# The second gate made in heads 3 to 7, GpSimd's zero points one head sooner, and the second layer's high part taken straight from PSUM

### What is the reference?

```python
x = L0_attn_x                                         # (8, 512, 512), one batch row per core
mod = (_silu(L0_c) @ L0_wmod).reshape(8, 6, 1, -1)
sa, ca, ga, sb, cb, gb = (mod[:, i] for i in range(6))
ga = (2 * (ga >= 0) - 1) * jnp.maximum(jnp.abs(ga), 0.25)
gb = (2 * (gb >= 0) - 1) * jnp.maximum(jnp.abs(gb), 0.25)
h = _layernorm(x) * (1 + ca) + sa
x = x + ga * attention(h)     # 8 heads of 64: softmax(q k^T / sqrt(8)) v, then @ Wo + bo
h = _layernorm(x) * (1 + cb) + sb
gate = silu(h @ ((wq_gate - 128) * s_gate[:, None]).T)      # 1408 hidden, int32 weights of 0 to 63
up = h @ ((wq_up - 128) * s_up[:, None]).T
x = x + gb * ((gate * up) @ ((wq_down - 128) * s_down[:, None]).T)
```

### What does the change do?

The columns of the three late modulations are made in heads 3 (two of them) and 4 instead of 3, 4 and 5, and VectorE copies them at the end of head 4 instead of head 6. GpSimd makes the second gate in head 5 instead of 7, and its diagonal too, which VectorE made after the last head. TensorE's product of the diagonal with ones moves into head 6, ScalarE's copy of it into head 7. GpSimd's four zero points move from heads 5, 6, 7 and behind to heads 4 to 7, its additions of the bias from heads 2, 5 and behind to heads 2, 3, 6 and 7. ScalarE's look at tile 4 leaves head 7; the looks of the feed-forward come after pieces 3, 4 and 5, and ScalarE's zero points begin after piece 6 instead of 4. The second flag is turned by TensorE after piece 7 instead of 6. In the second layer, `h2_hi` is computed from PSUM with scale and bias, ahead of `h32b`, and no longer copied from it; `h2_lo` now waits for both.

```diff
--- before.py
+++ after.py
@@ -378,6 +378,7 @@
 
 
         FILL = {0: (2, 1), 1: (3, 0), 2: (3, 1)}
+        LATE_AT = {3: (0, 1), 4: (2,)}
         SPREAD = [4 * 16, 6 * 16]
 
         @block.sync
@@ -723,10 +724,16 @@
 
                     pe.wait_ge(gate_done, 1)
                     fill(1, range(0, 12))
-                if 3 <= h < 3 + len(MODS_LATE):
+                if h == 3:
 
                     pe.wait_ge(pj_done, 2 * PAIRS)
-                    mod_columns(MODS_LATE, PJ, h - 3)
+                for n in LATE_AT.get(h, ()):
+                    mod_columns(MODS_LATE, PJ, n)
+                if h == H - 2:
+
+                    pe.wait_ge(gate_step, 6)
+                    pe.wait_ge(mod_col, 4)
+                    gate_rows(1, PJ)
                 if h > 1:
                     fill(h, range(6, 12))
                 pv(h, 0)
@@ -763,7 +770,6 @@
             flag_turn(0)
             output(0, (3,))
             output(1, (3,))
-            gate_rows(1, PJ)
             output(2, (1, 2, 3))
 
             pe.wait_ge(gate_done, 2)
@@ -839,7 +845,7 @@
                         turn_half(1)
                     if what == "up":
                         gate_up(i, general)
-                        if i == FIRST_OF_SECOND - 2:
+                        if i == FIRST_OF_SECOND - 1:
 
                             pe.wait_ge(g32_done, piece_before(FIRST_OF_SECOND))
                             flag_turn(1)
@@ -986,10 +992,9 @@
             v_his(3)
 
 
-            LOOK_AT = {2: (0,), 3: (1,), 4: (2,), 5: (3,), 7: (4,)}
-            LOOK_PIECES = {EARLY - 1: MT - 2, EARLY: MT - 1}
-            ZERO_PIECES = {EARLY: EARLY, EARLY + 1: EARLY + 1, EARLY + 2: EARLY + 2, EARLY + 3: EARLY + 3,
-                           FIRST_OF_SECOND: EARLY + 4, FIRST_OF_SECOND + 1: EARLY + 5, FIRST_OF_SECOND + 2: EARLY + 6}
+            LOOK_AT = {2: (0,), 3: (1,), 4: (2,), 5: (3,)}
+            LOOK_PIECES = {3: MT - 3, 4: MT - 2, 5: MT - 1}
+            ZERO_PIECES = {FIRST_OF_SECOND - 2 + n: EARLY + n for n in range(MT - EARLY)}
             for h in range(H):
                 if h < H - 1:
                     exps(h + 1, 0)
@@ -1005,6 +1010,9 @@
                 if h == 1:
                     act.wait_ge(gate_mm, 1)
                     act.activation(gate_a[:, :], PJ, ACT.Copy).then_inc(gate_done, 1)
+                if h == H - 1:
+                    act.wait_ge(gate_mm, 2)
+                    act.activation(gate_b[:, :], PJ, ACT.Copy).then_inc(gate_done, 1)
                 weights_hi(h, 2)
                 weights_hi(h, 3)
                 if h == H - 1:
@@ -1019,8 +1027,8 @@
                     proj_hi(*FILL[h])
             lower_half(H - 1)
             result_hi(PAIRS - 1)
+            look(EARLY)
             look(EARLY + 1)
-            look(EARLY + 2)
 
             def take_x1():
 
@@ -1039,7 +1047,6 @@
             def modulate2(half):
 
                 bank = NORM2_BANKS[half][0]
-                act.wait_ge(norm2_turned, 2 * half + 1)
                 if half:
 
                     act.wait_ge(h2_lo_done[0], KT // 2)
@@ -1049,21 +1056,21 @@
 
             def second_hi(half):
 
+                bank = NORM2_BANKS[half][0]
+                act.wait_ge(norm2_turned, 2 * half + 1)
                 for f in range(KT // 2):
-                    act.wait_ge(h2_32_done[0], KT // 2 * half + f + 1)
-                    act.activation(h2_hi[:, f, half * HALF:(half + 1) * HALF], h32b[:, f, :], ACT.Copy)\
+                    act.activation(h2_hi[:, f, half * HALF:(half + 1) * HALF], bank[:, f * HALF:(f + 1) * HALF],
+                                   ACT.Identity, bias=modc[:, SB, f:f + 1], scale=modc[:, CB, f:f + 1])\
                         .then_inc(h2_hi_done[0], 1)
 
 
-            act.wait_ge(gate_mm, 2)
-            act.activation(gate_b[:, :], PJ, ACT.Copy).then_inc(gate_done, 1)
             take_x1()
             act.wait_ge(mod_col, 4)
             normalise_odd(0)
+            second_hi(0)
             modulate2(0)
-            second_hi(0)
+            look(EARLY + 2)
             look(EARLY + 3)
-            look(EARLY + 4)
             act.wait_ge(scales_ready, 2)
             for i, (m, t0, t1) in enumerate(PIECES):
                 act.wait_ge(unit_ready, i + 1)
@@ -1073,9 +1080,9 @@
                 if i == 0:
                     normalise_odd(1)
                 if i == 1:
+                    second_hi(1)
+                if i == 2:
                     modulate2(1)
-                if i == 2:
-                    second_hi(1)
                 act.wait_ge(g32_done, i + 1)
                 if piece_before(i) is not None:
 
@@ -1258,14 +1265,11 @@
                     dve.tensor_scalar(modc[:, kind, :], PJ[:, n * KT:(n + 1) * KT], float(kind == CB), None, ALU.add)\
                         .then_inc(gate_step if kind == GB else mod_col, 1)
 
-            def diagonal(g):
-                dve.wait_ge(gate_step, 12 if g else 5)
-                if g:
-
-                    dve.wait_ge(gate_mm, 1)
+            def diagonal():
+                dve.wait_ge(gate_step, 5)
                 for f in range(KT):
                     d = dve.tensor_scalar(gate_diag[:, f * P:(f + 1) * P], ident[:, :],
-                                          gate_col[:, g, f:f + 1], None, ALU.mult)
+                                          gate_col[:, 0, f:f + 1], None, ALU.mult)
                 d.then_inc(diag_done, 1)
 
             dve.wait_ge(mod_mm, 1)
@@ -1330,15 +1334,14 @@
                 if h + 2 < H:
                     row_maxima(h + 2, 2)
                 if h == 0:
-                    diagonal(0)
+                    diagonal()
                 if h in FILL:
                     proj_lo(*FILL[h])
                 if h == 3:
                     split_lo(3, 0)
-                if h == H - 2:
+                if h == 4:
                     late_mods()
             group_look(0)
-            diagonal(1)
             join_halves(H - 1)
 
             dve.wait_ge(ahi_done, PAIRS)
@@ -1379,19 +1382,23 @@
             def modulate2(half):
 
                 bank = NORM2_BANKS[half][1]
+                if half:
+
+                    dve.wait_ge(h2_lo_done[1], KT // 2)
+                for n in range(KT // 2):
+                    f = KT // 2 + n
+                    dve.tensor_scalar(h32b[:, f, :], bank[:, n * HALF:(n + 1) * HALF], modc[:, CB, f:f + 1],
+                                      modc[:, SB, f:f + 1], ALU.mult, ALU.add).then_inc(h2_32_done[1], 1)
+
+            def second_hi(half):
+
+                bank = NORM2_BANKS[half][1]
                 dve.wait_ge(norm2_turned, 2 * half + 2)
                 dve.wait_ge(mod_col, 4)
                 for n in range(KT // 2):
                     f = KT // 2 + n
-                    dve.tensor_scalar(h32b[:, f, :], bank[:, n * HALF:(n + 1) * HALF], modc[:, CB, f:f + 1],
-                                      modc[:, SB, f:f + 1], ALU.mult, ALU.add).then_inc(h2_32_done[1], 1)
-
-            def second_hi(half):
-
-                for n in range(KT // 2):
-                    f = KT // 2 + n
-                    dve.wait_ge(h2_32_done[1], KT // 2 * half + n + 1)
-                    dve.tensor_copy(h2_hi[:, f, half * HALF:(half + 1) * HALF], h32b[:, f, :])\
+                    dve.tensor_scalar(h2_hi[:, f, half * HALF:(half + 1) * HALF], bank[:, n * HALF:(n + 1) * HALF],
+                                      modc[:, CB, f:f + 1], modc[:, SB, f:f + 1], ALU.mult, ALU.add)\
                         .then_inc(h2_hi_done[1], 1)
 
             def second_lo(half):
@@ -1400,6 +1407,7 @@
                 for n in range(KT // 2):
                     f = KT // 2 + n
                     dve.wait_ge(h2_hi_done[1], KT // 2 * half + n + 1)
+                    dve.wait_ge(h2_32_done[1], KT // 2 * half + n + 1)
                     dve.tensor_tensor(h2_lo[:, f, ts], h32b[:, f, :], h2_hi[:, f, ts].bitcast(F32),
                                       ALU.subtract).then_inc(h2_lo_done[1], 1)
 
@@ -1475,9 +1483,8 @@
                     gated(i)
                     if i == 2:
                         second_lo(1)
-                    if i == FIRST_OF_SECOND - 4:
+                    if i == FIRST_OF_SECOND - 2:
                         group_look(1)
-                    if i == FIRST_OF_SECOND - 3:
                         group_flag(1)
 
             def rest_of_results():
@@ -1572,6 +1579,13 @@
                 pool.wait_ge(gate_step, 11)
                 pool.tensor_tensor(gate_col[:, 1, :], gate_col[:, 1, :], gate_abs[:, 1, :], ALU.mult)\
                     .then_inc(gate_step, 1)
+                pool.wait_ge(gate_step, 12)
+
+                pool.wait_ge(gate_mm, 1)
+                for f in range(KT):
+                    d = pool.tensor_scalar(gate_diag[:, f * P:(f + 1) * P], ident[:, :],
+                                           gate_col[:, 1, f:f + 1], 1.0, ALU.mult, ALU.mult)
+                d.then_inc(diag_done, 1)
 
             def zero_point(m):
 
```

(27 more changed lines are left out.)

### What does the profiler show before the change?

How to read it: one execution, slowest core, us unless ns; L and a number is a source line. 1 busy time by engine, 2 the same in 40 slices (tenths; PEclk the granted TensorE clock), 3 DMA queues, 4 the chain that set the end, 5 groups by cost and what they waited for, 6 DMA issues and landing times.

```text
span 204.5 us, 2784 instructions; the slowest of 8 cores (199.6 to 204.5 us)
## 1 busy us (share of the span) xinstructions
PE 184.8 (90%) x994; PEld 153.9 (75%) x994; DVE 142.2 (70%) x251; ACT 119.7 (59%) x222; POOL 84.1 (41%) x83
## 2 busy tenths in 40 slices
PE   6949879999999999898899986999999999999950
PEld 6939768888888788576576764789998788889930
DVE  1687598687789969499797797888635454435491
ACT  3000758875276868999999638666576655423300
POOL 5259520659034797677697980221100000000050
PEclk9985969999999999999999999999999999999997
DMA  4999999331376469569995000000000000000014
GB/s 93 287 319 338 330 309 287 99 77 30 75 184 255 109 196 306 163 170 303 281 349 234 0 3 0 3 0 0 3 0 2 0 3 0 0 0 0 3 54 160
DMA packets 10898, 25.68 MB, mean 126 GB/s; under 512 B 1280, under 2 KB 1280, under 8 KB 10880
## 3 DMA queue, kind: packets, MB, share of 16 engines
q1 hardware_dynamic: 10880, 25.45, 40.7%
HBM read 20.47 MB, written 1.05 MB: 105 GB/s over the span
## 4 chain that ended last, share of the span: by engine, by line
PE 54%; DVE 19%; ACT 14%; issue 4%; DMA 4%; POOL 1%; SPq 1%; DVEq 0%; ACTq 0%
PE banks L803 11%; PE banks L502 11%; PE banks L578 5%; PE banks L552 5%; DMA wmod_stage<-wmod 4%; PE banks L822 3%; PE banks L828 3%; ACT square_out L948 3%; PE banks L538 3%; PE banks L539 2%; ACT pr L910 2%; ACT w_ff L955 2%; DVE gate_diag L1267 2%; PE banks L561 2%; PE banks L512 2%
## 5 line engine op out<-in xcount | busy, mean ns | idle before, releaser
L1528 POOL TENSOR_TENSOR pr<-pr,rinv 128x512 f32<-128x512 f32 x30 | 32.1, 1093 | 19.6 <-DVE rinv L1197 19.4
L803 PE MATMUL banks<-h_lo,w_ff 128*128 128x256 f32 (+1 forms) x136 | 26.2, 315 | 0.4 <-DVE h_lo L1403 0.4
L803 PE MATMUL banks<-h_hi,w_ff 128*128 128x256 f32 (+1 forms) x136 | 26.2, 315 | 0.1
L910 ACT ACTIVATE pr<-banks,negmax 128x512 f32<-128x512 f32 x32 | 22.0, 696 | 3.3 <-DVE negmax L1192 3.2
L1638 POOL TENSOR_TENSOR xr<-xr,t 128x512 f32<-128x512 f32 x2 | 2.6, 1334 | 51.8 <-DVE t L1440 51.8
L1201 DVE TENSOR_TENSOR pt_lo<-banks,pt_hi 128x512 fp32r<-128x512 f32 x32 | 20.9, 683 | 4.3 <-ACT pt_hi L916 4.3
L803 PEld LDWEIGHTS banks<-h_hi,w_ff 128*128 128x128 f32 x136 | 21.0, 190 | 2.8 <-issue 0.5
L803 PEld LDWEIGHTS banks<-h_lo,w_ff 128*128 128x128 f32 x136 | 20.7, 190 | 2.2 <-DVE h_lo L1403 0.6
L916 ACT ACTIVATE pt_hi<-banks 128x512 fp32r<-128x512 f32 x32 | 18.8, 607 | 5.1 <-PE banks L552 5.1
L1449 DVE SCALAR_TENSOR_TENSOR a_sb<-tanh_sb,banks 128x256 f32<-128x256 f32 (+1 forms) x17 | 8.5, 499 | 18.3 <-ACT tanh_sb L1070 17.8
L552 PEld LDWEIGHTS banks<-ident,pr 128*128 128x128 f32 x128 | 14.3, 140 | 6.9 <-DVE pt_lo L1201 5.1
(11 more groups left out here) (151 smaller groups left out, 408.8 us busy)
## 6 DMA issues: line engine op xcount, KB each, us to landing
w_raw<-w_ffn SPq DMA_DIRECT2D x11, 768.0 KB, 10.3
wmod_stage<-wmod SPq DMA_DIRECT2D x4, 1024.0 KB, 15.0
wmod_stage<-wmod SPq DMA_DIRECT2D x4, 512.0 KB, 9.0
kt<-k_hi SPq DMA_DIRECT2D x12, 128.0 KB, 2.3
xr<-x SPq DMA_DIRECT2D x4, 256.0 KB, 4.5
wq_stage<-w_q SPq DMA_DIRECT2D x2, 512.0 KB, 12.5
wk_stage<-w_k SPq DMA_DIRECT2D x2, 512.0 KB, 14.1
wv_stage<-w_v SPq DMA_DIRECT2D x2, 512.0 KB, 14.0
```

Of the source, the lines that this page charges most:

```text
L803: mm = pe.matmul(bank, lhs, (h2_lo if part == 1 else h2_hi)[:, k, t0:t1], start=(n == 0), stop=(n == KT * parts - 1))
L910: act.activation(pr[:, h % 2, st, :], SC[st], ACT.Exp, bias=negmax[:, h % 2, st:st + 1], scale=1.0, accum_out=ssum[:, h % 2, st:st + 1]).t ...
L1528: pool.tensor_tensor(row_, row_, rinv[:, h % 2, st:st + 1].to_broadcast([P, S]), ALU.mult)\
```

### How long did it take before?

| what | value |
|---|---|
| time, median of 3 (lowest, highest) | 206.17 us (205.76, 206.19) |
| the profiled execution: its time, its span on the slowest core (core 1) | 206.39 us, 204.5 us |
| spans of the 8 cores | 199.6 to 204.5 us |
| busy: PE, DVE, ACT, POOL | 184.8, 142.2, 119.7, 84.1 us |
| chain that ended last, by engine | PE 54%, DVE 19%, ACT 14%, issue 4%, DMA 4%, POOL 1% |
| PE busy from 112 to 118, 118 to 124, 124 to 137.6, 146 to 161 us | 6.00 of 6.00, 3.97 of 6.00, 12.41 of 13.60, 14.87 of 15.00 us |

### What happened to the run time?

Run time went up by 1.7%.

The changed kernel took 210.15 us (median of 4, 208.44 to 210.44) against 206.18 us before: 1.0169 times as long, interval 1.0133 to 1.0205.

A forecast was written before the change was run, and what follows sets the result against it. TensorE was taken as nearly always busy from about 134 us, so gains before that reach the end almost whole. Minus 2.4 us (diagonal) plus 0.4 us (flag, GpSimd) gave 204.2 us, range 203.0 to 205.6.

The forecast's parts named there:

- the term of 0.4 us for the late second flag and GpSimd's earlier work: Head 5 and feed-forward: longer GpSimd work and a flag one piece before its branch together cost 0.4 us.
- the condition: From about 134 us, feed-forward included: looks and zero points matter only if they make TensorE wait.
- half a microsecond at worst: Opposite case: stall at second flag adds half a microsecond, GpSimd's divisions slip 1 to 2 us; 206.8 us.
- ScalarE's zero points: Feed-forward: zero points matter only if TensorE waits; they got no term in the sum.
- the diagonal: Second gate, after the last head: diagonal moved to GpSimd in head 5 ends TensorE's a_lo wait, minus 2.4 us.
- the columns that leave head 5 and the product that comes into head 6 to cancel: Heads 5 and 6: up to 0.95 us of columns saved against 0.86 us of product added on TensorE, net nothing.
- a part of 0.4 us for GpSimd: Head 5: GpSimd's work grows some 1.5 us; its cost shares the 0.4 us with the second flag.
- GpSimd's half of the division for head 7: Ends near 112.5 us instead of 111.05, just ahead of its use at 112.63.
- the high part of the second layer, taken from PSUM: Second layer: h_hi comes forward, but the low product still waits for VectorE's parts; about 0.

### Why was the prediction wrong?

I forecast 204.2 us, a gain of 2.0; the kernel took 210.15 us, 4.0 more than before.

**The main cause of the loss.** The looks at the last three weight tiles now come behind pieces 3, 4 and 5 of the feed-forward, and the second flag one piece before its branch. TensorE waits 2.1 us for the reduced looks before it can turn the flag, and on five of eight cores the granted clock falls to 0.50 (1.2 GHz) right behind the wait: 16 matmuls in 5.26 us instead of 3.63. With looks and flag alone put back in the changed kernel, it took 206.80 us: 3.35 us less.

**The step that failed: the term of 0.4 us for the late second flag and GpSimd's earlier work.** The flag and its looks alone cost 3.35 us. The prediction said that "looks and zero points behind it matter only if they make TensorE wait"; the condition was right and I did not check it. I weighed the flag's own latency, two short VectorE operations, and took half a microsecond at worst. What sets it is the queue ahead: a look of 1.47 us on ScalarE, then tanh, then VectorE's whole piece 6, since the reduction stands behind that piece in VectorE's list. In the trace of before (core 1) the reduction ended 0.5 us ahead of TensorE's turn, so no more than that was to spare:

```profile
151.25 0.16 DVE L1222 TENSOR_REDUCE group_max<-squares 128x1 f32<-128x7 f32 x1 [1.04 <-ACT square_out L948]
...
151.91 0.27 PE L738 MATMUL banks<-ident,group_max 128*1 128x128 f32 x1
```

**Priced at nothing: ScalarE's zero points.** They start two pieces later, and the later ones of the list are no longer ready when TensorE wants the tile. In the changed kernel's trace one wait of 0.6 us is seen; with looks and flag back it was 1.3 us in two waits, and with the zero points put back too the kernel took 205.4 us, 1.4 less.

**Right: the diagonal.** I said that the second gate's diagonal on VectorE, 4.12 us, makes TensorE wait 2.4 us for a_lo. With nothing but the diagonal moved to GpSimd the kernel took 203.49 us, 0.9859 times before (interval 0.9827 to 0.9890), 2.7 us less. Counted from a mark in head 1 (the start of the first gate's product with ones), the last matmul of the slowest core ended 128.8 us on before and 126.1 to 126.2 with the diagonal moved. On six cores it came only 0.3 us sooner (126.5 before), and on core 0 it came 4.0 us sooner (130.1 before): there the granted clock had fallen to 0.86 between 118 and 124 us, around the same wait.

**Only half seen: what that diagonal was.** I read it on the slowest core alone. On six of eight cores the same four products took 0.86 us, and TensorE did not wait for a_lo. On cores 0 and 1 the first product took 0.27 us, but each of the other three ended only with an operation of GpSimd's, after 1.3 to 1.5 us. The rows of the kernel before, from the timeline: VectorE and GpSimd on core 2, then VectorE and GpSimd on core 1:

```profile
116.63 0.86 DVE L1267 TENSOR_SCALAR gate_diag<-ident,gate_col 128x128 f32<-128x128 f32 x4
115.25 3.58 POOL L1579 TENSOR_SCALAR w_ff<-w_raw 128x1536 fp32r<-128x1536 int32 x2
...
117.97 4.19 DVE L1267 TENSOR_SCALAR gate_diag<-ident,gate_col 128x128 f32<-128x128 f32 x4
116.60 2.98 POOL L1579 TENSOR_SCALAR w_ff<-w_raw 128x1536 fp32r<-128x1536 int32 x2
```

One of the two engines waits, on core 2 GpSimd (0.6 us), on core 1 VectorE (3.3 us). By the Trainium skill ("SBUF — State Buffer", section "SBUF: two separate sides") VectorE and GpSimd share a port pair as an exclusive lock, which a VectorE operation takes in a 2-port mode (`tensor_scalar` has one) or with two inputs in SBUF, and whoever starts first keeps it for the whole instruction. These rows agree with the waiting for whole instructions; who comes first they do not foretell, as GpSimd's second zero point is recorded 0.1 us ahead of VectorE's second product on both cores. So the gain existed for two cores out of eight, enough as the slowest sets the time, while the new waits stand on all eight. The other executions of the kernel before say the same: in one of them no core was above 201.6 us, and it took 203.43 us, as much as with the diagonal moved; in every other undisturbed one of those run beside the experiments at least one core was at 203.7 us or more, and they took 205.75 to 206.8.

**Undersized: the heads.** I took the columns that leave head 5 and the product that comes into head 6 to cancel, and a part of 0.4 us for GpSimd. From the mark in head 1 to the start of the last a_lo, a typical core took 52.5 us before and 54.6 after. GpSimd's zero points and bias a head sooner are 0.6 of it: with these on top of the moved diagonal, TensorE waited 1.0 us for divided weights instead of 0.2 and 1.6 for `pt_lo` instead of 0.8, but 0.8 instead of 1.2 for ScalarE. The gate's own move is most of the rest, 1.4 us more than with GpSimd's earlier work alone. I had asked only whether GpSimd's half of the division for head 7 would be in time (forecast 112.5 us; it ended at 113.8). What I missed is VectorE's half. In the changed kernel's timeline, core 5 (GpSimd, then VectorE):

```profile
108.76 1.41 POOL L1586 TENSOR_SCALAR gate_diag<-ident,gate_col 128x128 f32<-128x128 f32 x4
110.14 1.47 POOL L1593 TENSOR_SCALAR w_ff<-w_raw 128x1536 fp32r<-128x1536 int32 x1
111.58 2.22 POOL L1535 TENSOR_TENSOR pr<-pr,rinv 128x512 f32<-128x512 f32 x2
...
111.79 2.28 DVE L1259 TENSOR_SCALAR pr<-pr,rinv 128x512 f32<-128x512 f32 x2
114.00 1.27 DVE L1208 TENSOR_TENSOR pt_lo<-banks,pt_hi 128x512 fp32r<-128x512 f32 x2
```

And where the gate stayed in head 7 and only zero points and bias came sooner, core 4:

```profile
107.53 2.04 POOL L1524 TENSOR_TENSOR pr<-pr,rinv 128x512 f32<-128x512 f32 x2
...
110.62 0.88 DVE L1252 TENSOR_SCALAR pr<-pr,rinv 128x512 f32<-128x512 f32 x2
111.42 0.68 DVE L1201 TENSOR_TENSOR pt_lo<-banks,pt_hi 128x512 fp32r<-128x512 f32 x1
```

VectorE's two rows start 43.6 us behind the mark in both (marks at 68.2 and 67.0 us), but with gate and diagonal in head 5 GpSimd is still dividing, and VectorE takes 2.28 us instead of 0.88: the 1.4 us. `pt_lo` and the last head's turns stand behind it, and TensorE begins those at 114.7 us after a wait of 0.41 for `pt_lo`, so that the product with ones ahead of them, 0.86 us, is covered there. The two overlap: had VectorE not been slowed, TensorE would have come to those turns only the 0.41 us of its wait sooner, and the product would carry the rest (an estimate from these rows; no run parts the two).

**Right: the high part of the second layer, taken from PSUM, brings next to nothing.** The low product still waits for h_lo, 0.7 us instead of 0.4. From the start of a_lo to the first feed-forward product it is 9.7 us with it and 9.9 without.

The sum, in times of whole kernels: 206.2 before, 2.7 less for the diagonal, 0.2 more for GpSimd's earlier work, 1.7 for the gate's move (205.4 less 203.7, the high part from PSUM with it), 1.4 for ScalarE's zero points, 3.35 for looks and flag: 210.15 us. The gain of the diagonal has an interval of its own (0.9827 to 0.9890); the step of 0.2 is no larger than the spread of the runs, and the steps of 1.4 and 1.7 rest on few times (the 1.7 on two chips besides), with the traces agreeing at 1.2 and 1.4.

### What carries over to other kernels?

Before moving a small control step (a flag, a reduction) toward its use, list what stands ahead of it in every engine's queue, not its own latency; in a stretch where TensorE never waits, any wait costs itself and perhaps the clock behind it. Read a stall on all cores before pricing it: one that exists on two of eight cores is a gain only as large as the distance to the other six. And a gain from unloading one engine is best taken by the smallest move: here one loop moved to GpSimd beside its gate gave 2.7 us, and all that was moved around it cost 6.7.

### What was not expected of the hardware?

- Behind a wait of 2.1 us the granted clock fell to 0.50 on five cores and not on three, in one execution. The last matmul came 0.9 to 1.6 us later on the five than on cores 1 and 4. By the Trainium skill ("TensorE: Matmul & The Clock Gate", section "HAM oscillation — how this bites in real kernels") in a kernel that waits for DMA between its groups of matmuls, each group starts at the lower clock again; the five cores agree, the other three had the same wait without it. With the looks and the flag moved alone, the wait was 4.8 us and all eight cores showed 0.50 behind it.
- Which of VectorE and GpSimd waits for the other flipped between cores of one execution: four products of 128x128 took 0.86 or 4.19 us. With looks and flag moved alone it was core 5 whose a_lo came late (55.5 instead of 52.5 us after the mark), not core 0 or 1.
- A VectorE remainder over 128x1024 (Wo_lo) took 1.21 us near 101 us in the trace before, where GpSimd's division began 0.16 us behind it and took 1.94 us instead of 1.03. In the changed kernel GpSimd's zero point had begun 0.5 us ahead of it, and the remainder took 2.03 us.
